# New orders in the tail of a two-layer recurrent and expert kernel, and a diagonal level in two partition halves

## The edit

On ScalarE the key gate (`ffn_k`) of each lane moves from `tail_ffn` to directly behind the lane's two copies into `rF`. On VectorE lane 0's value gate (`tail_f2`) comes before its first growth of `rF`, then lane 1's; and the two halves of `att` are written in reverse order. On GpSimd the first totals come before `front_root`, and the first growth of `kF` before `front_rstd`. At level 6 the products of odd tiles go to partitions 64 to 127 of the bank, and ScalarE reads the two partition halves in two copies of half the size.

```diff
@@ level (TensorE), levels 5 and 6
                     for j in range(TILES):
                         for t in range(0, P, 2 * half):
+                            o = (j % 2) * HS if half == HS else t
                             left = slice(j * P + t, j * P + t + half)
                             right = slice(j * P + t + half, j * P + t + 2 * half)
-                            last = mm(ps[t:t + half, j * n:(j + 1) * n], kF[g][:, left], rF[g][:, :, right],
+                            last = mm(ps[o:o + half, j * n:(j + 1) * n], kF[g][:, left], rF[g][:, :, right],
                                       start=True, stop=True)
@@ level_block (ScalarE)
                 for n in range(HS // half):
                     rows, t = slice(2 * n * half, (2 * n + 1) * half), (2 * n + 1) * half
-                    last = af(a[rows, :, t:t + half], ps[rows], ACT.Copy)
+                    if l < LEVELS - 1:
+                        last = af(a[rows, :, t:t + half], ps[rows], ACT.Copy)
+                if l == LEVELS - 1:
+                    into = a_diag[g][0:half, :, :, half:].rearrange("p (s c) h t -> p s c h t", c=CH)
+                    for c in range(CH):
+                        o = ps[c * HS:(c + 1) * HS].rearrange("p (s c h) t -> p s c h t", s=SEQ, c=CH)
+                        last = af(into[:, :, c], o[:, :, c], ACT.Copy)
                 drains(last, g, f"level{l}")
@@ ScalarE
+            def tail_key(i, g):
+                drain(i, g, "ffn_k", ku[g][:], ACT.Relu)
+
             def tail_ffn(i, g):
-                drain(i, g, "ffn_k", ku[g][:], ACT.Relu)
                 drained(act, i, g, "ffn_k")
                 af(ksq[g][:], ku[g][:], ACT.Square).then_inc(done["ksq"][g], 1)
                 drain(i, g, "ffn_r", r2[g][:].rearrange("p j n -> p (j n)"), ACT.Sigmoid)
@@ turn (ScalarE)
                 tail_kv(i)
-                front_r(i + 1)
+                for g in both:
+                    front_r(i + 1, (g,))
+                    tail_key(i, g)
                 front_hi(i + 1)
@@ tail_ctx (VectorE)
-                    for name, js, ps in halves:
+                    for name, js, ps in reversed(halves):
                         drains(tt(att[g][:, js, :].rearrange("p j (h d) -> p j h d", d=AD),
@@ turn (VectorE)
                 tail_kvm(i)
-                start_grow(i + 1)
-                tail_f2(i)
+                for g in both:
+                    tail_f2(i, g)
+                    start_grow(i + 1, g)
                 tail_ctx(i)
@@ turn (GpSimd); before, start(i) was the totals and then grow_k(i, 0)
                 front_rk(i + 1)
                 front_r(i + 1)
+                first_totals(i + 1)
                 front_root(i + 1)
                 front_lo(i + 1)
+                grow_k(i + 1, 0)
                 for g in both:
                     if more:
                         front_rstd(i + 2, g)
-                start(i + 1)
                 tail_gate1(i)
```

More of the change, by code:

```diff
@@ L707, in front_hi, with front_r @@
                     af(xnT_hi[g][:], xnT[g][:], ACT.Copy).then_inc(done["xnT_hi"][g], 1)
-            def front_r(i):
-                for g in both:
+            def front_r(i, gs):
+                for g in gs:
                     ready(act, i, g, "rd")
@@ L799, in _ @@
                 front_values(0, g)
-            front_r(0)
+            front_r(0, both)
             front_hi(0)
@@ L824, in _ @@
             tail_kv(TURNS - 1)
+            for g in both:
+                tail_key(TURNS - 1, g)
             for g in both:
@@ L980, in front_diag, with start_grow @@
                 drains(ins, g, "diag")
[L982 to L985, removed]
+            def start_grow(i, g):
+                ready(dve, i, g, "rF0", NH, NH)
+                grow_r(i, g, 0)
             def scores(i, l):
@@ L1054, in tail_kvm, with tail_f2 @@
                               WT["head_mask"][:].unsqueeze(1).to_broadcast([P, SEQ, AH]), ALU.mult), g, "kvm")
[L1056 to L1061, removed]
+            def tail_f2(i, g):
+                full(dve, i, g, "ffn_v")
+                drained(dve, i, g, "ffn_r")
+                drains(tt(f2[g][:].rearrange("p j n -> p (j n)"), at("ffn_v", g)[:],
+                          r2[g][:].rearrange("p j n -> p (j n)"), ALU.mult), g, "ffn_v")
             def tail_ctx(i):
@@ L1132, in _ @@
                 front_diag(0, g)
-            start_grow(0)
+            for g in both:
+                start_grow(0, g)
             for g in both:
@@ L1169, in _ @@
             tail_kvm(TURNS - 1)
-            tail_f2(TURNS - 1)
+            for g in both:
+                tail_f2(TURNS - 1, g)
             tail_ctx(TURNS - 1)
@@ L1256, in front_lo, with first_totals @@
                        ).then_inc(done["xnT_lo"][g], 1)
-            def start(i):
+            def first_totals(i):
                 for g in both:
@@ L1261, in start @@
                 totals(i, 0)
-                grow_k(i, 0)
             def main(i, last_out=True):
@@ L1307, in _ @@
             front_lo(0)
-            start(0)
+            first_totals(0)
+            grow_k(0, 0)
             for g in both:
```

## The computation

```python
def layer0(x):                                   # x (32, 256, 128)
    xn = layernorm(x)
    z = layernorm(xn) * ln_g + ln_b
    w = sigmoid(z @ Wx @ Ww + bw); k = z @ Wk; v = z @ Wv; r = sigmoid(z @ Wr)   # 2 heads of 64
    # scan over the tokens, for each head:
    #   state = (1 - w_t)[:, None] * state + k_t[:, None] * v_t;  out_t = r_t @ state
    s = out @ Wo
    p = sigmoid(xn @ router.T); top 2 of 8 experts, weights scaled to sum 1
    f = sum_e weight_e * (relu(xn @ w1_e) ** 2 @ w2_e)
    return x + s * silu(f)

def layer1(x):
    xn = layernorm(x)
    q, k, v = relu(xn @ Wq.T + bq), relu(xn @ Wk.T + bk), xn @ Wv.T + bv         # 16 heads of 8
    kv, k_sum = k.T @ v, k.sum(tokens)           # per sequence and head
    y = (q @ kv) / max(q @ k_sum, 1e-6) + xn
    s = layernorm(y) * gamma + beta
    prev = xn shifted by one token
    xr, xk = mu_r * xn + (1 - mu_r) * prev, mu_k * xn + (1 - mu_k) * prev
    f = sigmoid(xr @ W_r.T) * (relu(xk @ W_k.T) ** 2 @ W_v.T)
    return x + s * silu(f)
```

## Where the time went without the edit

| | |
|---|---|
| median of the timed runs | 629.85 us |
| the profiled execution: its own time | 629.26 us |
| its span in the profile | 627.5 us |
| TensorE (PE) busy | 561.7 us, 90% |
| VectorE (DVE) busy | 515.3 us, 82% |
| ScalarE (ACT) busy | 398.1 us, 63% |
| GpSimd (POOL) busy | 360.7 us, 57% |
| granted TensorE clock, mean | 0.973 |

### One profiled run, no edit

The page is one execution under the profiler, slowest core; times in us unless marked ns, Lnnn a source line. Parts: engine busy times, 40 slices in busy tenths (PEclk is TensorE's granted clock), DMA queues, the critical chain, the costliest instruction groups (busy, mean ns, idle before and its releaser), DMA issues. The chain is left out here.

```text
span 627.5 us, 17359 instructions
## 1 busy us (share of the span) xinstructions
PE 561.7 (90%) x6186; PEld 464.8 (74%) x6186; DVE 515.3 (82%) x1575; ACT 398.1 (63%) x830; POOL 360.7 (57%) x383
## 2 busy tenths in 40 slices
PE   4759999999979999999989999899999999899680
PEld 3448977788668977789667887789777986689470
DVE  6778389987999789987999879997999879687755
ACT  5617757566946769368755669378675769438252
POOL 4666147952696446953577525973569526764205
PEclk9969999999999999999999999999999999999795
DMA  7055013522145030631243120640325311540101
GB/s 249 3 169 137 1 34 83 148 46 69 34 146 127 1 101 12 184 79 31 71 136 107 31 79 23 160 113 13 89 62 163 51 34 34 150 125 1 33 2 33
DMA packets 47489, 49.69 MB, mean 79 GB/s; under 512 B 5952, under 2 KB 30528, under 8 KB 47296
## 3 DMA queue, kind: packets, MB, share of 16 engines
q1 hardware_dynamic: 47424, 48.74, 27.8%
HBM read 44.27 MB, written 4.46 MB: 78 GB/s over the span
## 5 line engine op out<-in xcount | busy, mean ns | idle before, releaser
L657 ACT ACTIVATE act_sq<-u 128x512 f32<-128x512 f32 x128 | 76.1, 624 | 107.9 <-DVE u L902 83.6
L466 PEld LDWEIGHTS bank_y<-late,act_sq 128*128 128x128 f32 x1024 | 124.3, 192 | 5.4
L1226 POOL TENSOR_TENSOR kF<-kF,tot 128x256 f32<-128x256 f32 x96 | 90.1, 958 | 63.6 <-PE bank_c L443 32.3
L466 PE MATMUL bank_y<-late,act_sq 128*128 128x128 f32 x1024 | 124.6, 275 | 0.0
L893 DVE TENSOR_TENSOR rF<-rF,tot 128x512 f32<-128x512 f32 x96 | 87.8, 948 | 15.3 <-PE bank_c L443 11.7
L902 DVE SCALAR_TENSOR_TENSOR u<-bank_h,cw_b 128x512 f32<-128x512 f32 x128 | 83.5, 682 | 17.8 <-PE bank_h L459 17.3
L457 PE MATMUL bank_h<-xnT_hi,w_hi 128*128 128x512 f32 x128 | 59.0, 461 | 5.6 <-DVE att L1073 4.2
L1197 POOL TENSOR_TENSOR rs<-ve,minus_half 128x4 f32<-128x4 f32 x32 | 32.5, 1017 | 54.8 <-DVE ve L861 52.1
L1298 POOL TENSOR_TENSOR o_out<-att,x 128x512 f32<-128x512 f32 x16 | 20.8, 1300 | 64.2 <-DVE att L1095 64.2
L458 PE MATMUL bank_h<-xnT_hi,w_lo 128*128 128x512 f32 x128 | 51.1, 399 | 0.0
L459 PE MATMUL bank_h<-xnT_lo,w_hi 128*128 128x512 f32 x128 | 51.1, 399 | 0.0
(11 more groups left out here) (162 smaller groups left out, 1411.4 us busy)
## 6 DMA issues: line engine op xcount, KB each, us to landing
cw_b<-cw_rows SPq DMA_DIRECT2D x128, 256.0 KB, 4.4
x_in<-x SPq DMA_DIRECT2D x16, 256.0 KB, 3.2
x_res<-x SPq DMA_DIRECT2D x16, 256.0 KB, 3.2
out<-o_out SPq DMA_DIRECT2D x16, 256.0 KB, 2.3
late<-in_late SPq DMA_DIRECT2D x1, 1024.0 KB, 8.0
cw_rows<-rootT SPq DMA_DIRECT2D x64, 4.0 KB, 1.4
vw<-in_w SPq DMA_DIRECT2D x1, 512.0 KB, 6.2
early<-in_early SPq DMA_DIRECT2D x1, 483.0 KB, 4.9
```

The lines of the kernel that those rows point to most:

```text
L466: last = mm(at("moe", g)[:, j * P:(j + 1) * P], act_sq[g][:, j * P:(j + 1) * P], w2[:, e, :], start=(e == 0 and j == 0), stop=(e == E - 1) ...
L657: af(act_sq[g][:], u[g][:], ACT.Square).then_inc(done["act_sq"][g], 1)
L1226: tt(left, left, pairs(g, l)[:, :, 1:2].to_broadcast([P, G // (2 * half), half]), ALU.mult).then_inc(done["kF_level"][g], 1)
```

## Timing with the edit

About level: a run takes 0.42% more time than it did.

The kernel after takes 633.61 us (median of 20 runs, 632.70 to 636.27), the kernel before in the same runs 631.29 us (20 runs, 626.92 to 634.77): a ratio of 1.0042, 95% interval 1.0024 to 1.0059. It is slower by 0.4%, and it is much steadier than the kernel before. The profiled execution took 634.28 us; its span is 632.5 us against 627.5 us.

A forecast was written before the change was run, and what follows sets the result against it. VectorE, not TensorE, was taken to set the tail's pace. Gains of 3.5 us (tail), 2.8 us (level 6) and half a microsecond (last tail) were put at some 6.5 us, less a little for returning waits: 624.0 us, range 618.5 to 629.0.

The forecast's parts named there:

- The reversed `att` halves: Tail: bank h comes free one half, 0.41 us, sooner and this reaches the end; with 0.1 us extra, 3.5 us over 7 turns.
- TensorE's waits in the tail do not count: Tail: VectorE sets the pace, so nearly all of TensorE's waits removed by earlier value and key gates turn into waiting elsewhere.
- GpSimd's earlier totals and growth no longer slow VectorE's growth but now meet its mask copies; I put 0.1 us of gain on that: Tail: moving GpSimd's totals and growth earlier swaps one meeting with VectorE for another, for a gain of 0.1 us a turn.
- mask copies stretched by over a microsecond: Tail, slower case: GpSimd's growth stretches VectorE's mask copies by over a microsecond a turn; about 634 us, chance of slower 0.06.
- Level 6: Level 6: spreading saves TensorE up to 0.87 us; after ScalarE's copies and slack about 0.35 us a turn, 2.8 us over 8.
- the last tail: Tail of the last turn: a gain of half a microsecond.

## Looking back

### Why the prediction was wrong

I had forecast 624.0 us, 618.5 to 629.0; it became 633.6 us, beside 631.3 us of the kernel before. The main cause of the slowdown is that GpSimd's first growth of `kF`, moved to run straight behind `xnT_lo`, stands in VectorE's way in every middle turn: with that one growth moved back behind GpSimd's powers (`front_rstd`) the kernel took 626.7 us in place of 633.6, and a turn 71.67 in place of 73.12 us. In these traces many VectorE instructions do not run beside GpSimd's: the one that starts second is longer by up to a whole instruction of the other, as a step of VectorE that took 0.17 us alone and 1.28 us beside `xnT_lo`.

- **The reversed `att` halves: the gain arrived.** I had said bank h comes free 0.41 us sooner and with it TensorE's first expert products, 3.5 us in seven turns with a small extra. From VectorE's first `dmax` (the divisor of `att`) to the first expert product it went from 2.05 to 1.47 us, 4.3 us over the seven turns. The reversal was not undone alone, so what it did apart from VectorE's other order is not shown.
- **TensorE's waits in the tail do not count: right, but the move was not free.** The 1.83 us before ctx_hi became 0.21 us, and 1.25 us appeared one product earlier, for `kvm`. With ScalarE's key gates put back the kernel did not slow down; it took 628.2 us, 5.5 us less than the kernel after. The early gates push `xnT_lo` from 3.4 to 4.6 us behind TensorE's first key product of the tail, which I had not followed, and the growth of `kF` then starts while VectorE works on lane 1.
- **"GpSimd's earlier totals and growth no longer slow VectorE's growth but now meet its mask copies; I put 0.1 us of gain on that": the step that failed.** The meeting was seen, its price was guessed. VectorE's growth and value gates did become free (from `kvm` to `dmax` 3.26 us in place of 3.68 in a long turn of before, but 3.25 in a short one). The growth of `kF` stretched the last step of lane 1's statistics from 0.17 to 0.77 us and its mask copy from 0.45 to 0.71 us, and brought GpSimd on early enough for `ysum` to start ahead of VectorE's growth of level 1, 3.31 us against 2.47 us with the growth moved back. Less 0.29 us between `kvm` and `dmax`, that is a loss of 1.45 us a turn. I had named mask copies stretched by over a microsecond, with 634 us, as the way to a slower kernel, and gave it a chance of 0.06. That is near to what happened, but the copy itself grew by only 0.26 us; that the time came out as named is partly luck, since `ysum` and level 6 added losses that I had not counted.
- **I read one turn and took it for all.** The rows of the tail came from a long turn, where VectorE had already lost a race against `xnT_lo`. Four of six turns of that profile were short, by 2.3 us. Against a long turn the change gains 0.55 us; against a short one it loses 1.76 us. The kernel after meets both the growth of `kF` and `ysum` in every middle turn, so it lost the short turns.
- **Level 6: the saving on TensorE right, its worth wrong.** 1.96 to 1.09 us as forecast, ScalarE's copies 1.07 to 1.57 us as estimated. I had left 0.35 us a turn after the slack of 0.8 us ahead of expert 6. Counted from the start of level 6, TensorE reached expert 6's product 0.17 us sooner than before (7.27 us for 7.44), after a wait of 0.22 us for the squares. But the same queue goes on: in the kernel before, expert 7's squares, behind the level 7 copy and the centring, were ready at about 289.26 us (288.63 plus 0.63 for one square) for a product at 289.58 us, a slack of 0.32 us. In the kernel after they come 0.64 us later behind expert 5's, TensorE waits 0.28 us for them, and a middle turn lost 0.47 us. With the new level 6 alone on the kernel before, the stage from level 6 to the mix summed to 109.08 us against 107.27 us; 1.8 us lost, not 2.8 us gained. The Trainium skill's "TensorEngine Tiling (Array Packing)", section "PSUM Bottleneck", warns of this: tiling makes TensorE faster but not the emptying of PSUM. The trace agrees, 0.87 us saved and 0.50 us added to the copies.
- **The sum.** The terms 3.5, 2.8 and 0.5 us make 6.8 us and not 6.5. The 0.5 us was for the last tail; from its key product to the end of the span it went from 27.43 to 27.33 us, a gain of 0.1 us.

What is left open: VectorE's new order was not undone alone. The kernel after with GpSimd's whole order put back took 625.6 us, 0.5% under the kernel before beside it (628.8 us); whether it would win the 1.8 us more with level 6 put back as well was not tried, nor whether the level 6 products are worth their place if VectorE made one of the two copies.

### What to carry to other kernels

Work moved forward on an engine that is not the bottleneck still has to be placed against what the bottleneck does at that moment: look at which of VectorE's instructions GpSimd will run beside, small ones on a chain above all, since here a 0.17 us step waited for a whole instruction and took 1.28 us. Read several turns before you take rows for a sum; when a loop has two kinds of turn, ask which of them the change will leave. And when TensorE gains in a stage, follow the queue that feeds it to the end of the stage, with the slack at each product, not only at the next one.

### What the runs showed of the hardware

- Two instructions, one of VectorE and one of GpSimd, that start within 0.01 us of each other fall one way or the other from turn to turn, and VectorE, where it loses, pays for a whole instruction: 0.17 or 1.28 us for a step over 4 elements. The times of the kernel before spread over 10 us (70 runs) in steps of about 2.4 us, as the count of its long turns would give, while the kernel after, where `xnT_lo` starts during VectorE's statistics, which it does not hold up, stays within 3.6 us (20 runs).
- GpSimd's power (`rs_x`, 128x8) does not hold VectorE up. In the kernel after its two powers run from 326.48 to 330.37 us, the second from 328.3 us, and VectorE's two growths of `rF`, with two SBUF inputs, take 0.69 and 0.68 us beside them; two such growths with GpSimd idle took 1.31 us. It is GpSimd's two powers that take 3.89 us in place of 3.32. VectorE's timeline beside them:

```profile
327.59 0.68 DVE L1071 TENSOR_TENSOR f<-bank_h,r 128x512 f32<-128x512 f32 x1
328.19 0.69 DVE L906 TENSOR_TENSOR rF<-rF,decay 128x512 f32<-128x512 f32 x1
328.79 0.68 DVE L1071 TENSOR_TENSOR f<-bank_h,r 128x512 f32<-128x512 f32 x1
329.39 0.68 DVE L906 TENSOR_TENSOR rF<-rF,decay 128x512 f32<-128x512 f32 x1
```

- Halving a copy on ScalarE does not halve its time: 0.54 us each for 64x512 (1.07 for two), 0.39 us for 64x256 (1.57 for four). By these an estimate of the part that does not shrink is 0.24 us a copy.
